# Turning the edge attributes once, during the second pass of a sort, in a four-layer graph network kernel

## The diff under test

The attributes are turned in the second sort pass, one block after each ranked block: SyncE loads a block into attr[0], TensorE turns it into ht_bank0 (free in that phase), ScalarE copies it to attr_t[0] and stores it to a new DRAM tensor of ten rows. In the TR round the four turning matmuls, the ScalarE copy and the two semaphores between them are gone; attr_t is loaded from the ten rows, and the wait for the load stands ahead of the product that reads it. The load of an odd block (q = 1) is issued at the start of its own pair, and no longer a pair ahead.

```diff
+        turned_dram = nc.dram_tensor("turned_dram", [EDIM, EPAD], F32).ap()
...
# SyncE, between the two passes' reloads of the records
+                        if n == 1:
+                            sp.wait_ge(padded, 32)
+                            with sp.Fori(0, BLOCKS) as b:
+                                sp.wait_ge(attr_turned, b + 1)
+                                sp.sem_inc(sp_turn, 1)
+                                sp.dma_start(attr[0][:], attr_v[bass.ds(b, 1)].rearrange("o p k f -> (o p) k f")).then_inc(attr_in, 16)
...
# SyncE, TR round
-                    if kind == TR and not (isinstance(i, int) and i == PAIRS - 1):
-                        load_attr(i + 1)
+                    if kind == TR:
+                        load_attr(i, 1)
+                        if not (isinstance(i, int) and i == PAIRS - 1):
+                            load_attr(i + 1, 0)
...
-                def load_attr(i, r=r):
-                    for q in range(2):
-
-                        sp.wait_ge(at_ready[q], at_ready.at(r, i))
-                        sp.sem_inc(sp_turn, 1)
-                        sp.dma_start(attr[q][:], attr_v[bass.ds(block_of(i, q, r), 1)].rearrange("o p k f -> (o p) k f")).then_inc(extra_in[q], 16)
+                def load_attr(i, q, r=r):
+
+                    sp.wait_ge(val_ready[q], val_ready.at(r, i))
+                    sp.sem_inc(sp_turn, 1)
+                    sp.dma_start(attr_t[q][:], turned_v[:, bass.ds(block_of(i, q, r), 1)].rearrange("f o e -> f (o e)")).then_inc(extra_in[q], 16)
...
# TensorE, ranking loop of the second pass
+                    def turn_attributes(b):
+
+                        pe.wait_ge(attr_in, (b + 1) * 16)
+                        pe.wait_ge(attr_copied, b + 1)
+                        for k in range(CPB):
+                            last = pe.matmul(ht_bank[0][0:EDIM, k * P:(k + 1) * P], attr[0][:, CPB - 1 - k, :], flip[:],
+                                             start=True, stop=True, skip_group_check=True)
+                        last.then_inc(attr_turned, 1)
+
                     with pe.Fori(0, BLOCKS - 1) as b:
                         rank_block(b, False)
+                        if n == 1:
+                            turn_attributes(b)
                     rank_block(BLOCKS - 1, True)
+                    if n == 1:
+                        turn_attributes(BLOCKS - 1)
+                        pe.wait_ge(attr_copied, BLOCKS + 1)
...
# TensorE, TR round
+                    pe.wait_ge(gts_ready[q], gts_ready.at(r, i + 1))
+                    pe.matmul(pe_bank[2 + q][:], wq_t[:], gdst_t[q][:], start=True, stop=True)
+                    pe.matmul(pe_bank[q][:], wk_t[:], gsrc_t[q][:], start=True, stop=False)
                     pe.wait_ge(extra_in[q], extra_in.at(r, i + 1))
-                    pe.wait_ge(gts_ready[q], gts_ready.at(r, i + 1))
-                    for k in range(CPB):
-                        last = pe.matmul(pe_bank[q][0:EDIM, k * P:(k + 1) * P], attr[q][:, CPB - 1 - k, :], flip[:],
-                                         start=True, stop=True, skip_group_check=True)
-                    last.then_inc(at_ready[q], 1)
-                    pe.matmul(pe_bank[2 + q][:], wq_t[:], gdst_t[q][:], start=True, stop=True)
-                    pe.wait_ge(ats_ready[q], ats_ready.at(r, i + 1))
-                    pe.matmul(pe_bank[q][:], wk_t[:], gsrc_t[q][:], start=True, stop=False)
                     pe.matmul(pe_bank[q][:], we_t[:], attr_t[q][:], start=False, stop=True).then_inc(lin_ready[q], 1)
...
# ScalarE, before the rounds
+            with act.Fori(0, BLOCKS) as b:
+                act.wait_ge(attr_turned, b + 2)
+                act.wait_ge(attr_out, b * 16 + 1)
+                act.activation(attr_t[0][:], ht_bank[0][0:EDIM, :], ACT.Copy).then_inc(attr_copied, 1)
+                act.wait_ge(attr_copied, b + 2)
+                act.dma_start(turned_to[:, bass.ds(b, 1)].rearrange("f o e -> f (o e)"), attr_t[0][:]).then_inc(attr_out, 16)
...
# ScalarE, TR round
                 def tr_keys(i, q, r=r):
-                    act.wait_ge(at_ready[q], at_ready.at(r, i + 1))
-                    act.activation(attr_t[q][:], pe_bank[q][0:EDIM, :], ACT.Copy).then_inc(ats_ready[q], 1)
                     start_marks(i, q, r)
```

More of the change, by code:

```diff
@@ L293, in gnn_kernel @@
         rec_in = sem("rec_in")
+        attr_in, attr_turned, attr_copied, attr_out = (sem(n) for n in ("attr_in", "attr_turned", "attr_copied", "attr_out"))
         bn_var, bn_coef = sem("bn_var"), sem("bn_coef")
@@ L312, in gnn_kernel @@
         score_ready = edge_stage("score_ready", [R_TR])
-        at_ready = edge_stage("at_ready", [R_TR])
-        ats_ready = edge_stage("ats_ready", [R_TR])
         val_ready = edge_stage("val_ready", soft_rounds)
@@ L504, in _ @@
                          zeros[0:1, 0:(EPAD - E) * EDIM]).then_inc(padded, 16)
+            attr_v = attr_dram.rearrange("(b k p) f -> b p k f", k=CPB, p=P)
             for t in range(2):
@@ L524, in _ @@
             sp.wait_ge(padded, 48)
+            sp.wait_ge(attr_out, BLOCKS * 16 + 1)
             sp.wait_ge(tables_done, 1)
             weight_v = weight_dram.rearrange("(i q e) -> i q e", q=2, e=BLOCK)
-            attr_v = attr_dram.rearrange("(b k p) f -> b p k f", k=CPB, p=P)
+            turned_v = turned_dram.rearrange("f (b e) -> f b e", e=BLOCK)
             for r in range(NR):
@@ L584, in _ @@
                 if kind == TR:
-                    load_attr(0)
+                    load_attr(0, 0)
                 if kind == GAT:
@@ L993, in _ @@
                               zeros[0:p, 0:j * P]).then_inc(zeroed, 16)
+            turned_to = turned_dram.rearrange("f (b e) -> f b e", e=BLOCK)
+            with act.Fori(0, BLOCKS) as b:
[4 more added lines that the diff above has]
+                act.dma_start(turned_to[:, bass.ds(b, 1)].rearrange("f o e -> f (o e)"), attr_t[0][:]).then_inc(attr_out, 16)
             act.wait_ge(tables_done, 1)
@@ L1344, in _ @@
             build_tables(0)
-            for semaphore in (*counted, placed, *slot_ready):
+            for semaphore in (*counted, placed, *slot_ready, attr_turned, attr_copied, attr_out):
                 dve.sem_inc(semaphore, 1)
```

## The computation

```python
q_all, k_all, v_all = x @ Wq.T + bq, x @ Wk.T + bk, x @ Wv.T + bv
e = edge_attr @ We.T                       # [50000, 10] @ [10, 128]
q = q_all[dst]; k = k_all[src] + e; v = v_all[src] + e
alpha = (q * k).sum(-1) * scale
amax = segment_max(alpha, dst); ex = exp(alpha - amax[dst])
w = ex / segment_sum(ex, dst)[dst]
out = segment_sum(v * w[:, None], dst) + x @ Wskip.T + bskip
h = relu(out)                              # then a batch norm over the nodes, and a layer norm
```

## Baseline

| | before |
|---|---|
| median of three runs | 13801.16 us |
| the profiled execution: own time, span | 13802.47 us, 13800.4 us |
| PE busy / weight loads | 8693.7 us (63%) / 6010.8 us (44%) |
| DVE busy | 7435.0 us (54%) |
| ACT busy | 4911.6 us (36%) |
| POOL busy | 7617.5 us (55%) |
| mean granted clock | 0.713 |
| DMA packets, those under 512 B | 1169328, 283837 |

### One profiled run, no edit

The page is one execution under the profiler, slowest core; times in us unless marked ns, Lnnn a source line. Parts: engine busy times, 40 slices in busy tenths (PEclk is TensorE's granted clock), DMA queues, the critical chain, the costliest instruction groups (busy, mean ns, idle before and its releaser), DMA issues. The chain is left out here.

```text
span 13800.4 us, 226816 instructions
## 1 busy us (share of the span) xinstructions
PE 8693.7 (63%) x39191; PEld 6010.8 (44%) x39290; DVE 7435.0 (54%) x21146; ACT 4911.6 (36%) x11502; POOL 7617.5 (55%) x9015
## 2 busy tenths in 40 slices
PE   6765566666656656665666666544444468888855
PEld 2132455455544544444444555333333334444444
DVE  7765355477732222222222555688888855555566
ACT  0000222366632222222222444455555532222267
POOL 1747566566656666666666666433343346666600
PEclk9985666666666666776776777666666678888866
DMA  7000455466645545554554666433333333333367
GB/s 309 2 3 2 152 171 169 151 208 204 203 152 168 171 147 170 171 168 150 175 167 147 212 214 208 152 117 123 121 117 124 120 111 116 114 112 115 104 219 248
DMA packets 1169328, 2072.18 MB, mean 150 GB/s; under 512 B 283837, under 2 KB 292600, under 8 KB 1156370
## 3 DMA queue, kind: packets, MB, share of 16 engines
q1 hardware_dynamic: 662400, 1128.29, 26.6%
q10 hardware_dynamic: 268534, 564.37, 10.7%
q0 software_dynamic: 238336, 378.92, 10.0%
HBM read 1358.91 MB, written 773.68 MB: 155 GB/s over the span
## 5 line engine op out<-in xcount | busy, mean ns | idle before, releaser
L666 POOL DMA_INDIRECT agg<-y_rows,s_idx x3136 | 3196.3, 1019 | 2723.6 <-issue 1150.3
L922 PE MATMUL o_bank<-w_r,h_t 128*128 128x128 f32 x12544 | 2539.1, 365 | 0.0
L922 PEld LDWEIGHTS o_bank<-w_r,h_t 128*128 128x128 f32 x12544 | 2164.3, 260 | 527.4 <-issue 526.5
L1079 ACT ACTIVATE h_t<-ht_bank 128x512 f32<-128x512 f32 (+1 forms) x1568 | 887.5, 593 | 3281.6 <-PE ht_bank L913 3146.4
L1644 DVE TENSOR_TENSOR total<-o_bank,agg_in 128x512 f32<-128x512 f32 (+1 forms) x1568 | 1032.4, 686 | 1809.7 <-DMA agg_in<-agg 1233.5
L919 PE MATMUL o_bank<-b_parts,ones_parts 3*128 3x512 bf16 (+1 forms) x1568 | 777.1, 496 | 1267.2 <-ACT h_t L1079 1035.5
L657 POOL DMA_INDIRECT gath<-node_a,g_idx x1176 | 1132.0, 963 | 638.3 <-issue 291.4
L913 PE MATMUL ht_bank<-ident,h_in 128*128 128x128 f32 x6272 | 1210.0, 355 | 379.4 <-issue 279.8
L816 PE MATMUL edge_bank<-ident,gath 128*128 128x128 f32 x2352 | 538.6, 373 | 1423.5 <-DMA gath<-node_a,g_idx 567.7
L1443 DVE COPY g_idx<-idx 128x8 int32 (+1 forms) x784 | 153.4, 196 | 2203.9 <-DMA gath<-node_a,g_idx 950.8
L913 PEld LDWEIGHTS ht_bank<-ident,h_in 128*128 128x128 f32 x6272 | 1024.5, 189 | 592.4 <-issue 507.3
(11 more groups left out here) (266 smaller groups left out, 15121.3 us busy)
## 6 DMA issues: line engine op xcount, KB each, us to landing
agg_in<-agg SPq DMA_DIRECT2D x1560, 256.0 KB
node_a<-h_out ACTq DMA_DIRECT2D x780, 256.0 KB
h_in<-node_a SPq DMA_DIRECT2D x780, 256.0 KB
node_x<-h_out ACTq DMA_DIRECT2D x392, 256.0 KB
node_b<-h_out ACTq DMA_DIRECT2D x392, 256.0 KB
h_in<-node_x SPq DMA_DIRECT2D x390, 256.0 KB
h_in<-node_b SPq DMA_DIRECT2D x390, 256.0 KB
agg<-zeros ACTq DMA_DIRECT2D x96, 1024.0 KB
```

Of the source, the lines that this page charges most:

```text
L666: pool.indirect_dma_start(agg[order(r)], bass.IndirectOffsetOnAxis(s_idx[q][:, k:k + 1], 0), y_rows[q][:, k, :], None, bounds_check=N - 1, ...
L922: last = pe.matmul(o_bank[s][0:p, j * P:(j + 1) * P], h_t[s][:, j, 0:p], w_r[r][:], start=False, stop=j == RPP - 1, skip_group_check=True)
L1079: act.activation(h_t[s][:, :, 0:p], ht_bank[s][:].rearrange("p (j n) -> p j n", j=RPP)[:, :, 0:p], ACT.Copy).then_inc(ht_ready[s], 1)
```

## Forecast, written ahead of the run

GpSimd's stores were taken to pace the second sort pass, and VectorE's waits for keys to bound the transformer round's gain. From 13801 us, minus 115 there, plus 20 for the sort, came 13706 us, range 13620 to 13775.

## Timing with the edit

Run time stayed within half a per cent, up by 0.22%.

The kernel with the change takes 13832.89 us (median of 40 runs, 13807.52 to 13856.47) against 13802.55 us before (40 runs, 13780.93 to 13821.26). The ratio is 1.0022, with a 95% interval of 1.0017 to 1.0027: 30 us slower, where 95 us faster was forecast.

What follows compares the result with a forecast made beforehand.

Steps and rivals of the forecast that it cites:

- The sort pass would take the work nearly free: Second sort pass: GpSimd's stores pace it, so the added turning costs 0 to 50 us over 98 blocks, 20 in the middle.
- GpSimd would not take the gain back: Transformer round: GpSimd has room, with 182.3 us of waiting for TensorE's transposes in 1200 us.
- the later loads would be hidden: Transformer round: odd blocks' later attribute load is issued ahead of the transposes and should be hidden; no cost given.
- The key product's wait for ScalarE's copy: Transformer round: 0.67 us a block leaves TensorE; with turning 2.1 us, 206 us over 98 if TensorE alone set the pace.
- VectorE's waits for the keys: Transformer round: VectorE's product waits 1.1 us a block for keys, 108 us in all; earlier keys find VectorE busy.
- 7 us more for the units: Transformer round: 115 us gain taken instead of 108 us, since the units that follow also start earlier.
- The durations of all other matmuls would stay: Matmuls the change doesn't touch: the prediction states no change in their durations and gives no term for it.
- The strongest way to a slower kernel: Second sort pass: block grows from 5.1 to 6.8 us, costing 165 us against 115 gained, 13850 us; slower given 0.07.

## Review

### Why the prediction was wrong

The change moved the turning of edge attributes from the transformer round into the second pass of a sort. The forecast was 13706 us; 13832.89 us were measured, against 13802.55 us before (ratio 1.0022, interval 1.0017 to 1.0027).

**The main cause.** With four short matmuls less in each block, TensorE worked less and waited more, and was granted the half clock (1.2 GHz) more often. The granted clock of the transformer round fell from 0.84 to 0.79. In each pair of edge blocks the odd block's keys are computed ahead of a wait for VectorE's scan of the block before. What was removed there, 1.04 us of turning and a wait of 1.39 us for ScalarE's copy, only made that wait longer, 3.87 us instead of 1.24 us. Call edge stretch the time from the odd block's score product to the even block's, in which the even keys are computed, and units' stretch the time from there to the next odd score product, with the units of 1024 nodes and the odd block's keys. Per pair, half clock in the units' stretch rose from 4.03 to 9.39 us, and that stretch grew from 25.81 to 27.60 us, while the edge stretch shrank only from 14.77 to 13.80 us. That it is the clock was shown by adding work: with four matmuls without use put where the turning had stood, and nothing else changed, the kernel with the change came back to 13794.72 us (ratio 1.0001 to the kernel before, interval 0.9992 to 1.001), at a granted clock of 0.85 and 3.67 us of half clock in the units' stretch. With two larger ones put into the 3.9 us in which TensorE waits for a scan, it took 13727.14 us (0.9953, interval 0.9938 to 0.9969), and the score product behind that wait took 1.12 us instead of 2.08 us in most pairs.

The Trainium skill says on its page "TensorE: Matmul & The Clock Gate", section "What's actually happening", that "the default state is throttled, and activity releases the throttle". The traces agree: in the second sort pass, where the same matmuls were added, the granted clock rose from 0.62 to 0.84, and in the transformer round, where they were taken away, it fell from 0.84 to 0.79.

Point by point:

- *The sort pass would take the work nearly free (20 us in the middle).* Right, and it was less. GpSimd still starts 80 stores in 100 us, the last store of the sort starts 1127.5 us after the first against 1127.8 us before, and with the sort's part alone the kernel took 13783.4 us, ratio 0.9998 (0.9989 to 1.0007).
- *GpSimd would not take the gain back, and the later loads would be hidden.* Right, though there was no gain to take back: GpSimd's waits for TensorE's transposes grew from 182.3 to 206.6 us in 1200 us, and no wait of TensorE for the attribute load shows in the transformer round.
- *The key product's wait for ScalarE's copy, 0.67 us a block, was counted as TensorE time saved, up to the bound of the next point.* This step failed. The 39.0 us in the trace of before are 29 waits, not 59, and all of them stand in odd blocks, at most 1.39 us each. There VectorE is still in its scans when the keys arrive, and doesn't wait for them. In even blocks the query product, over 1.5 us long in 27 of 29, already covered the copy. With the turning work kept and only the copy and its wait gone, the edge stretch went from 14.77 to 14.61 us, less than two traces of the same round differ by (14.77 and 14.53 us). The mean over 58 blocks had spread a wait over blocks that didn't have it.
- *VectorE's waits for the keys, 108 us in all, bound the gain, and 115 us would come.* This is the term of the sum that failed. As a bound for the edge blocks alone the 108 us held, but the forecast took the gain as all of it, and 7 us more for the units. Those 64.9 us were 29 waits of 2.2 us on average, all in even blocks; they fell to 30.9 us. The edge stretch gained 0.97 us a pair, or 48 us over 49 pairs, instead of 115 us.
- *The durations of all other matmuls would stay.* This was assumed without being said, as a term of nothing, and it turned the sign: the units' stretch, which was to start earlier and gain, lost 1.79 us a pair, or 88 us over 49 pairs. The same 928 node matmuls took 162.0 us instead of 143.2 us, the value product 976 instead of 842 ns. The trace of before already held the warning: a wait of 1.39 us for the copy, one of 1.24 us ahead of the row transposes, and an odd score product of 2.08 us behind them, while the even one took 1.12 us.
- *The strongest way to a slower kernel was a longer sort pass, 165 us.* It didn't happen. What did happen, a lower clock in the transformer round, was no rival of the forecast, though the rows of before show the granted clock of a stretch beside its busy time: 0.93 with TensorE busy for 70 of 100 us in the first sort pass, 0.62 with 56 in the second.

What stays open: two traces of the same transformer round differ by 0.46 us a pair, so the size of each stretch's gain and loss is less sure than the signs. And the timed loss of 30 us can't be divided exactly between the even blocks and the odd ones. With idle matmuls where the even blocks' turning had stood, and none in the odd blocks, the kernel took 13808.0 us (1.001, interval 1.0001 to 1.0019), about half way, and the interval overlaps that of idle matmuls in both.

### What to carry to other kernels

Before work is taken from TensorE, look at the granted clock and at what the engine does around its waits: where it already goes back and forth between the two levels, matmuls off the path can hold the clock up for those on it, and removing them can cost more than it saves, as here (30 us lost instead of 95 gained). Read a group's wait with its count of times and find out in which blocks the times lie; a mean over all blocks hides that a wait belongs to the blocks whose result isn't needed yet. An experiment with matmuls whose result nobody reads, in the place of those removed, keeps every other part of the change and so tells the clock from order, loads and waits; here it gave the 30 us back.

### What the runs showed of the hardware

The half clock can stand behind short waits. In the kernel before, between 11700 and 12900 us, 26 of the 30 odd score products, behind waits of at most 1.39 us and 1.25 us, took over 1.8 us (1.12 us at full clock). With one wait of 3.5 to 3.9 us in the kernel after, 28 of 28 did. Filling part of that wait with two matmuls of 128x512 values, so that 1.8 to 2.0 us of it were left, brought this down to 11 of 30 and made the kernel 0.5% faster than before the change, for work without any use.
